# Tree routing done tile by tile inside the cross attention, first tree's tables ahead of the others

**Profiler page.** The page is one execution under the profiler, slowest core; times in us unless marked ns, Lnnn a source line. Parts: engine busy times, 40 slices in busy tenths (PEclk is TensorE's granted clock), DMA queues, the critical chain, the costliest instruction groups (busy, mean ns, idle before and its releaser), DMA issues.

```text
span 988.4 us, 17512 instructions
## 1 busy us (share of the span) xinstructions
PE 888.2 (90%) x4901; PEld 737.8 (75%) x4902; DVE 579.7 (59%) x1234; ACT 365.1 (37%) x708; POOL 261.0 (26%) x294
## 2 busy tenths in 40 slices
PE   5889999999889999999722899999999599999998
PEld 4467999999778999998612676777777478888886
DVE  3874555555775544544388788788688334443332
ACT  2443222222342222222161577677566223322221
POOL 0440111112153111111173343444554232210000
PEclk8999999999999999999855899899999799999999
DMA  6431111111351111103501685795775333322211
GB/s 246 144 101 39 59 58 58 54 54 60 119 170 43 44 42 42 42 32 117 130 13 42 195 271 181 209 278 178 218 225 180 99 101 101 105 79 66 64 59 53
DMA packets 62891, 108.10 MB, mean 109 GB/s; under 512 B 10792, under 2 KB 27326, under 8 KB 62854
## 3 DMA queue, kind: packets, MB, share of 16 engines
q1 hardware_dynamic: 51574, 82.45, 25.6%
q0 software_dynamic: 11280, 25.20, 9.5%
HBM read 82.23 MB, written 36.96 MB: 121 GB/s over the span
## 4 chain that ended last, share of the span: by engine, by line
PE 79%; DVE 9%; issue 4%; DMA 3%; ACT 2%; POOL 1%; SPq 1%; ACTq 1%; DVEq 0%; POOLq 0%
PE pT L993 8%; PE pZ L422 7%; PE pZ L423 7%; PE pZ L424 7%; PE pS L422 7%; PE pS L424 7%; PE pS L423 7%; PE pS L985 4%; PE pS L1003 3%; PE pT L788 3%; PE pS L1004 2%; PE pE L841 1%; DVE c_norm L1414 1%; PE pT L1045 1%; PE pE L422 1%
## 5 line engine op out<-in xcount | busy, mean ns | idle before, releaser
L1917 POOL DMA_INDIRECT x_slot<-norm_rows,slot_index x93 | 94.3, 1014 | 119.9 <-PE pS L985 92.1
L993 PE MATMUL pT<-x_slotT,w_leaf 128*64 128x128 f32 x744 | 105.7, 287 | 2.9 <-ACT x_slotT L1246 2.9
L993 PEld LDWEIGHTS pT<-x_slotT,w_leaf 128*64 128x64 f32 x744 | 82.5, 141 | 19.3 <-issue 13.7
L422 PE MATMUL pZ<-ctx_hi,PT_hi 128*128 128x384 f32 x256 | 90.0, 351 | 0.0
L423 PE MATMUL pZ<-ctx_lo,PT_hi 128*128 128x384 f32 x256 | 86.8, 339 | 0.0
L424 PE MATMUL pZ<-ctx_hi,PT_lo 128*128 128x384 f32 x256 | 86.7, 339 | 0.0
L422 PE MATMUL pS<-ctxT_hi,q_hi 128*128 128x512 f32 x192 | 80.1, 417 | 1.3 <-DVE q_lo L1398 1.3
L424 PE MATMUL pS<-ctxT_hi,q_lo 128*128 128x512 f32 x192 | 76.1, 396 | 0.0
L423 PE MATMUL pS<-ctxT_lo,q_hi 128*128 128x512 f32 x192 | 76.0, 396 | 0.0
L1439 DVE TENSOR_TENSOR PT_lo<-pT,PT_hi 128x512 fp32r<-128x512 f32 x64 | 44.1, 691 | 50.0 <-ACT PT_hi L1138 49.9
L1138 ACT CAST PT_hi<-pT 128x512 fp32r<-128x512 f32 x64 | 37.3, 586 | 89.3 <-PE pT L788 89.3
(11 more groups left out here) (257 smaller groups left out, 2021.0 us busy)
## 6 DMA issues: line engine op xcount, KB each, us to landing
slot_rows<-y_slot SPq DMA_DIRECT2D x93, 256.0 KB
c_raw<-in_ctx_dram SPq DMA_DIRECT2D x80, 192.0 KB, 2.7
x_raw<-in_x_dram SPq DMA_DIRECT2D x16, 256.0 KB, 2.7
x_res<-in_x_dram SPq DMA_DIRECT2D x16, 256.0 KB, 2.8
mid_rows<-x_mid SPq DMA_DIRECT2D x16, 256.0 KB, 2.0
norm_rows<-x_norm SPq DMA_DIRECT2D x16, 256.0 KB, 2.0
mid_tile<-mid_rows SPq DMA_DIRECT2D x16, 256.0 KB, 2.7
out_dram<-out_tile SPq DMA_DIRECT2D x16, 256.0 KB, 2.0
```

What stands on the lines that cost most here:

```text
L422: pe.matmul(dst, left[0], right[0], start=first, stop=False)
L993: last = pe.matmul(pT[q][0:HID, 0:P], w1_leaf[q][:, k * HID:(k + 1) * HID], x_slotT[q][:, k * P:(k + 1) * P], start=k == 0, stop=k == KD - 1)
L1917: g.indirect_dma_start(out=x_slot[q][:, :], out_offset=None, in_=norm_rows, in_offset=bass.IndirectOffsetOnAxis(ap=slot_index[:, j + f * H ...
```

**Starting point.**

- median of 3 runs: 986.9 us (981.81 to 989.09)
- the profiled execution: 990.41 us, span 988.4 us
- TensorE busy: 888.2 us (90%)
- VectorE busy: 579.7 us (59%)
- ScalarE busy: 365.1 us (37%)
- GpSimd busy: 261.0 us (26%)

**Reference program.**

```python
x = x + cross_attention(layernorm(x), ctx)
xf = layernorm(x)
def tree(xf):                       # three of these: k, v, q
    cur = 0
    for _ in range(4):              # 15 nodes, 16 leaves
        cur = 2 * cur + 1 + (xf @ node_w[cur] + node_b[cur] >= 0)
    l = cur - 15
    return relu(xf @ w1[l] + b1[l]) @ w2[l] + b2[l]
x = x + softmax(tree_q(xf) @ tree_k(xf).T * scale) @ tree_v(xf)
```

**Patch.** GpSimd walks the trees of each tile one step after its scores (`follow_paths`), and keeps in `earlier` the count of the tiles before, so that two matmuls a tree give the ranks. VectorE compares the scores with `node_limit` directly. Half of ScalarE's first high halves of `w2` are made before the last normalised tile is copied. The positions, one-hots and leaves of the first tree are made ahead of those of the others, which are made among the first leaf tiles; GpSimd makes the low halves of `w2` two leaves at a time, most of them after four gathers. The first leaf pass is written out in full, not looped.

```diff
 # VectorE, cross attention
-nc.vector.tensor_tensor(node_scores[:, ds(e, 1), :], pE[:, 0:F * NODES], node_bias[:, :], ALU.add)
+at_least(dve, path_step, e * PATH_STEPS)
+nc.vector.tensor_tensor(right[...], pE[:, 0:F * NODES], node_limit[:, :], ALU.is_ge).then_inc(nodes_ready, 1)
 # GpSimd, cross attention
+def follow_paths(e):
+    wait_apart(pool, nodes_ready, e + 1)
+    for k in range(4):
+        ...
+        if k == 0:
+            g.tensor_copy(wide[:, :, :, 1], own).then_inc(path_step, 1)
+            g.tensor_scalar(wide[:, :, :, 0], own, -1.0, 1.0, ALU.mult, ALU.add).then_inc(path_step, 1)
+            wait_apart(pool, path_step, e * PATH_STEPS + 2)
+        else:
+            g.tensor_tensor(wide[:, :, :, 1], reach[k - 1][:, :, :], own, ALU.mult).then_inc(path_step, 1)
+            wait_apart(pool, path_step, e * PATH_STEPS + (2 * k + 1))
+            g.tensor_tensor(wide[:, :, :, 0], reach[k - 1][:, :, :], wide[:, :, :, 1], ALU.subtract).then_inc(path_step, 1)
+            wait_apart(pool, path_step, e * PATH_STEPS + (2 * k + 2))
+    g.tensor_tensor(earlier[:, :, ds(e * LEAVES + LEAVES, LEAVES)], earlier[:, :, ds(e * LEAVES, LEAVES)],
+                    onehot_h[:, :, ds(e * LEAVES, LEAVES)], ALU.add).then_inc(paths_ready, 1)
+    wait_apart(pool, paths_ready, e + 1)
 with pool.Fori(TQ - 1, NT - 3) as e:
+    follow_paths(e - 1)
     tail(e)
     x_root(e + 3)
     mid_root(e)
 for e in range(NT - 3, NT):
+    follow_paths(e - 1)
     tail(e)
     mid_root(e)
+follow_paths(NT - 1)
 # ScalarE
 def norm_T(e):
+    if isinstance(e, int) and e == NT - 1:
+        first_w2_high(range(0, 8, 4))
     act.wait_ge(n_turned, e + 1)
 # TensorE, ranks
-for back in range(1, NT, 4):
-    pe.matmul(bank(f)[:, back * LEAVES:W], ones_h[:, :], fours[:, f, 0:W - back * LEAVES], ...)
-last = pe.matmul(bank(f)[:, 0:W], before[:, :], onehot_h[:, f, :], ...)
+pe.matmul(bank(f)[:, 0:(NT + 1) * LEAVES], ones_h[:, :], earlier[:, f, :], start=True, stop=False)
+pe.matmul(bank(f)[:, 0:(NT + 1) * LEAVES], before[:, :], onehot_h[:, f, :], start=False, stop=True)
 # VectorE, router: the walk over all tiles (right, reach, onehot, pairs, fours) is gone
-one_hots(0)
-table(0)
-...  # leaves of all trees
-one_hots(1)
+positions(0)
+one_hots(0)
+leaves_of(0)
+table(0)
+for f in range(1, F):
+    positions(f)
+    leaves_of(f)
 # VectorE, first leaf pass
-if f == 0 and edge and m == 1:
-    one_hots(2)
-if f == 0 and edge and m == 2:
+if f == 0 and m in (1, 2):
+    one_hots(m)
+if f == 0 and m == 3:
     table(1)
     table(2)
 # GpSimd, low halves of w2
-for l in range(4, LEAVES, 4):
-    pool.wait_ge(w2_hi_ready, 2 * (l + 4))
-    g.tensor_tensor(w2_lo[0][0:HID, l:l + 4, :], ...)
+pool.wait_ge(ranks_read, 1)
+first_w2_low(2)
+first_w2_low(4)
 ...
+                    if f == 0 and j == 3:
+                        for l in range(6, LEAVES, 2):
+                            first_w2_low(l)
```

More of the change, by code:

```diff
@@ L87, in build @@
         ident = sb("ident", [P, P])
-        node_scores = sb("node_scores", [P, NT, F * NODES])
+        onehot_h = sb("onehot_h", [P, F, (NT + 1) * LEAVES], F16)
+        earlier = sb("earlier", [P, F, (NT + 1) * LEAVES], F16)
+        before = sb("before", [P, P], F16)
+        ones_h = sb("ones_h", [P, P], F16)
+        iota_i = sb("iota_i", [P, P], I32)
+        iota_f = sb("iota_f", [P, P])
+        token_i = sb("token_i", [P, NT], I32)
+        token_f = sb("token_f", [P, NT])
         slot_index = sb("slot_index", [P, F * HI_PAD], I32)
@@ L114, in build @@
         node_bias = sb("node_bias", [P, F * NODES])
+        node_limit = sb("node_limit", [P, F * NODES])
+        right = sb("right", [P, F, NODES], F16)
+        reach = [sb(f"reach{k}", [P, F, 2 ** k], F16) for k in range(1, 4)]
         c_raw = [sb(f"c_raw{i}", [P, DC]) for i in range(4)]
@@ L204, in build @@
         FT = F * NT
[L205 to L212, removed]
         n_leaf = sb("n_leaf", [P, F * LEAVES], I32)
-        n_tiles_i = sb("n_tiles_i", [P, F * LEAVES], I32)
+        n_rows_i = sb("n_rows_i", [P, F * LEAVES], I32)
         scan = [sb(f"scan{i}", [P, F, LEAVES]) for i in range(5)]
-        n_tiles = sb("n_tiles", [P, F, LEAVES])
         base = sb("base", [P, F, LEAVES])
@@ L219, in build @@
         pos = sb("pos", [P, FT])
[L220 to L225, removed]
+        part_i = sb("part_i", [P, 2, FT], I32)
+        part = sb("part", [P, 2, FT])
         lo_hot = sb("lo_hot", [P, FT, P], F16)
@@ L231, in build @@
         leaf_m = sb("leaf_m", [P, F * HI_PAD])
+        tile_row = sb("tile_row", [P, HI_PAD])
         route_scope.close()
@@ L354, in build @@
         route_step = sem("route_step")
-        onehots_ready = sem("onehots_ready")
+        limit_ready = sem("limit_ready")
+        path_step = sem("path_step")
+        paths_ready = sem("paths_ready")
+        ranks_read = sem("ranks_read")
         ranks_filled = sem("ranks_filled")
@@ L466, in walk @@
                 step(m, (m + n0) % 4)
-            turn(0)
-            with engine.Fori(1, TQ - 1) as i:
+            written_out = TQ - 1 if n0 == 0 else 1
+            for i in range(written_out):
                 turn(i)
+            if written_out < TQ - 1:
+                with engine.Fori(written_out, TQ - 1) as i:
+                    turn(i)
             for m in range(SLOT_TILES, SLOT_TILES + 2):
@@ L475, in walk @@
                     key_tile(TQ - 1)
+        PATH_STEPS = 8
         W2_IN = 16
@@ L943, in _ @@
             turn_b1(0)
-            pe.wait_ge(route_consts, 4)
-            W = (NT + 1) * LEAVES
-            pe.wait_ge(onehots_ready, 1)
+            pe.wait_ge(route_consts, 6)
+            pe.wait_ge(paths_ready, NT)
             for f in range(F):
-                for back in range(1, NT, 4):
[L952 to L956, removed]
+                pe.matmul(bank(f)[:, 0:(NT + 1) * LEAVES], ones_h[:, :], earlier[:, f, :], start=True, stop=False)
+                pe.matmul(bank(f)[:, 0:(NT + 1) * LEAVES], before[:, :], onehot_h[:, f, :], start=False, stop=True
+                          ).then_inc(ranks_filled, 1)
             pe.wait_ge(b1_placed, 1)
@@ L1012, in step @@
                         turn_b1(f + 1)
+                    if f == 0 and m in (1, 2):
+                        pe.wait_ge(ranks_read, m + 1)
                     if not edge or m < SLOT_TILES:
@@ L1016, in step @@
                         first_layer(m - 1, (q + 1) % 2)
-                    if f == 0 and edge and m in (1, 2):
-                        find_slots(m)
+                    if f == 0 and m in (2, 3):
+                        find_slots(m - 1)
+                    if f == 0 and edge and 2 <= m < 2 + LEAVES:
+                        pe.wait_ge(w2_lo_ready, m - 1)
+                    if f > 0 and edge and m == 2:
+                        pe.wait_ge(w2_lo_ready, LEAVES * (f + 1))
                     if edge and m == 2:
-                        pe.wait_ge(w2_lo_ready, LEAVES * (f + 1))
                         pe.wait_ge(b2_placed, 32 * (f + 1))
@@ L1148, in z_hi, with first_w2_high @@
                 nc.scalar.copy(zT_hi[:, :], zT[:, :]).then_inc(zT_hi_ready, 1)
+            def first_w2_high(leaves):
+                act.wait_ge(w2_first_in, 16)
+                act.wait_ge(z_filled, NT)
+                for l in leaves:
+                    for half in range(2):
+                        nc.scalar.copy(w2_hi[0][half * HID:(half + 1) * HID, l:l + 4, :], w2_raw[0][0:HID, l:l + 4, :]
+                                       ).then_inc(w2_hi_ready, 4)
             def norm_T(e):
+                if isinstance(e, int) and e == NT - 1:
+                    first_w2_high(range(0, 8, 4))
                 act.wait_ge(n_turned, e + 1)
@@ L1226, in _ @@
             b2_high(0)
[L1227 to L1232, removed]
+            first_w2_high(range(8, LEAVES, 4))
             for f in range(F):
@@ L1261, in step @@
                         hidden_one(m - 1, (q + 1) % 2)
-                    if edge and m == 2 and f + 1 < F:
+                    if edge and m == (7 if f == 0 else 2) and f + 1 < F:
                         b2_high(f + 1)
@@ L1494, in nodes @@
                 dve.wait_ge(nodes_filled, e + 1)
-                nc.vector.tensor_tensor(node_scores[:, ds(e, 1), :], pE[:, 0:F * NODES], node_bias[:, :], ALU.add
-                                        ).then_inc(nodes_ready, 1)
+                at_least(dve, path_step, e * PATH_STEPS)
+                nc.vector.tensor_tensor(right[:, :, :].rearrange("p f n -> p (f n)"), pE[:, 0:F * NODES],
+                                        node_limit[:, :], ALU.is_ge).then_inc(nodes_ready, 1)
             def step(n, front, back, tail, ahead, passing=None):
@@ L1539, in step @@
                 if isinstance(n, int) and n == 0:
+                    dve.wait_ge(node_in, 16 * 2 * F)
+                    nc.vector.tensor_scalar(node_limit[:, :], node_bias[:, :], -1.0, None, ALU.mult).then_inc(limit_ready, 1)
+                    dve.wait_ge(limit_ready, 1)
```

(139 more changed lines are left out.)

**Effect.** Slower: a run takes 1.4% more time than it did.

The changed kernel takes 999.64 us (median of 4 runs, 997.94 to 1000.95) against 985.68 us before (median of 4): a ratio of 1.0142, 95% interval 1.0099 to 1.0185. It is slower by 1.4%, 14 us. The profiled execution took 999.04 us.

The account below looks back on a forecast made before the run. One serial chain, mostly VectorE, was taken as the bound: 37.7 - 22.1 - 13.0 + 5.9 + 4 + 2.5 + 10.5 + 2.5 = 28.0, about 9.7 us less; net 7 after give-back, so 979.5 us, between 970 and 987.

Parts of the forecast that it names:

- the router's chain would shrink: From the copy of the last normalised tile to the first slot table: 37.7 us becomes 28.0, about 9.7 us less.
- the six rank matmuls: In the router, ahead of the first slot table: six matmuls giving the ranks, an estimated 2.5 us.
- from the counts to the table: Router's end, to the first slot table: 13.0 us before, estimated 10.5, plus 2.5 for casts that meet GpSimd.
- this copy would slip by 5.9 us: Copy of the last normalised tile, at 494.80: behind four ScalarE copies ending at 500.6, it moves by about 5.9 us.
- fifteen of sixteen walks hide in the cross attention: Tree walks run during cross attention, where TensorE sets the pace; the router's 22.1 us block of walk and casts goes.
- The strongest way to slower: GpSimd's walk ahead of the tail delays output projection 1 us in 14 steps; 996 us; slower by over 1%: 0.08.
- some is given back, about 2.5 us: First leaf tiles: one-hots and positions of trees two and three, and GpSimd subtractions beside VectorE's casts, cost about 2.5 us.

**Why the prediction was wrong.**

The main cause, outright: the router became 15.5 us shorter, but the changed kernel took 999.64 us where 985.68 were measured before, because the change put pieces of work into in-order queues ahead of what the critical chain needed, and these cost more than it won. The largest is GpSimd's five subtractions of low halves behind the fourth gather, which hold up VectorE: with these five left out alone (zeros from ScalarE in their place) the kernel took 990.75 us. With that and three other waits taken away it took 977.71, against 987.05 before. The three others are a walk on GpSimd ahead of the low half that TensorE waits for (998.24 us with that order turned round alone), four high-half copies on ScalarE ahead of the last normalised tile (996.19 with them put behind it), and the second tree's output bias in the queue of the stores (997.47 with it made at tile 4, not 7). Their sizes are less sure one by one, since the intervals of these runs overlap that of the changed kernel; that each wait goes with its edit is seen in the traces.

The collision of GpSimd and VectorE stood in the kernel before, inside the router:

```profile
503.62 14.00 POOL L1883 TENSOR_TENSOR w_lo<-w_raw,w_hi 64x2048 fp32r<-64x2048 f32 x3 [2.57 <-ACT w_hi L1231]
504.02 4.39 DVE L1622 COPY fours<-pairs 128x96 f16<-128x96 f16 x1
...
508.74 4.52 DVE L1626 CAST iota_f<-iota_i 128x128 f32<-128x128 int32 x1
```

The cast of 16 columns that follows took 6.33 us, beside the last subtraction and the clearing of GpSimd's gather buffers. Measured by the length of such operations undisturbed, some 0.2 us, VectorE lost about 14.7 us there. In the changed kernel two casts of the router lose 3.6 us to GpSimd and five operations behind the table 10.1. So the change moved the collision to the first leaf tiles and did not remove it.

- **That the router's chain would shrink was right.** The prediction had 22.1 us from the transposed copy of the last tile to the first table; it measured 22.1 (505.33 to 527.46). That the two are equal is in part luck: the six rank matmuls, put at 2.5 us without a row to rest on, took 1.5, and from the counts to the table, put at 13.0, it took 14.2. Most of the saving is the collision's more than the walk's: the copy of 4.39 us is gone and the two casts of 4.52 and 6.33 take 0.22 and 0.17.
- **That this copy would slip by 5.9 us behind ScalarE's four high-half copies was right in mechanism.** With them put back behind it, it came 5.2 us earlier, at 500.1. But the cross attention itself had slipped by 5.3 us, and with it the request for the weights that these copies need, so the whole delay was 10.5 us.
- **The step "fifteen of sixteen walks hide in the cross attention" failed in two places.** At the change of batches GpSimd is already late from splitting the second context, and a walk of 3.5 us ahead of the low half of the attention result made TensorE wait 3.6 us, with a granted clock of 0.66 in the 5 us behind it; that alone set the cross attention back by some 5 us. In the step of the last tile the walk held the low half back once more, and TensorE waited 1.5 us longer than before. The strongest way to slower that was named, 1 us in each of 14 steps, did not happen: in the other steps the tiles came as far apart as before (25.1 us in the loops).
- **The step "some is given back, about 2.5 us" failed worst.** That term, for the router work of trees two and three and for subtractions beside VectorE's casts, was 10.7 us up to the first finished tile. The router work is worth some 2 us; it is the subtractions that were mis-sized. The collision had a price in the trace of before already, the cast at 6.33 us; the prediction used that row for what the change takes away, and charged 2.5 us for what it puts among the leaf tiles. In the changed kernel five operations of 0.2 to 0.7 us took 1.5 to 3.1.
- **Two terms were missing.** The second tree's bias, moved from tile 2 to tile 7, stopped the store queue, and VectorE waited 5.7 us for free buffers. And the request for the second tree's weights waits for the second and third tables, which are made at tile 3 instead of tile 2: it came 3.5 us behind the first finished tile, not with it (558.2 against 554.7; before 549.0 and 549.1), and ScalarE waited 4.0 us for the weights, where the kernel before had no such wait. That wait is still there (5.2 us) with the other four gone; taking it away was not tried, so what it costs is not shown.

At the 17th gather of the first pass, half way through it, the forecast was 7 us early and the kernel 13.3 late. Of these 20 us the slip of the cross attention makes 5.3 and the mis-sized term 8.2; 7.6 are lost behind the first finished tile, where the bias made at tile 4 alone gives back 5.0. The copies that slipped by 5.2 us, not 5.9, take 0.7 off.

What stays open: with zeros from ScalarE the low halves of ten leaves are left out, so 977.71 us is not the time of a finished kernel; where those subtractions should go was not tried.

**What to carry to other kernels.**

When a collision between GpSimd and VectorE shows in the rows of before, follow the GpSimd work to where the change puts it and charge the same price there: here an operation of VectorE that it held up ended only when the GpSimd instruction beside it did (a shift of 0.17 us took 3.08 beside a subtraction of 2.36), while a reduction beside one kept its 0.69 us. Work moved to an engine with idle time costs nothing only if nothing behind it in that queue is awaited: check each place where the engine is late already, above all where loops change, and each transfer whose landing the moved work needs. A queue that carries both stores and late preparations stops the stores when a preparation is put off.

**What the runs showed that was not expected.**

Small GpSimd instructions were cheap here: those of the walk take 0.19 to 0.28 us for 3 to 48 columns where nothing holds them up (one took 1.06 beside a subtraction on VectorE), and nine in a chain took 2.5 us in straight code and 3.5 with the waits of the loop. And a gain ahead of another wait is partly swallowed by it: with the tail put ahead of the walk, 4.7 us at the first table were 1.5 us at the 17th gather. That the four edits give more together than the sum of each alone would fit this, but the runs are too few to show it.
